# Attention scores of a one-core kernel by Strassen's seven products, with x turned by DMA

## The chip, the core and the metric

The kernel runs on one core of a Trainium2 chip. The metric is the device time of one execution in microseconds (us); the median of three runs of the kernel before is 1730.75 (1729.89 to 1730.83). The engines are called PE (TensorE, matmuls), ACT (ScalarE), DVE (VectorE), POOL (GpSimd) and SP (the engine that issues the DMAs here). "Pair" is one (image, head); there are 8 images times 4 heads, so 32 pairs.

## The reference

x has 8 images of 32 x 32 positions and 256 channels, in fp32. Attention runs over the 1024 positions of an image, with 4 heads of 256 channels each:

```
qkv = jnp.einsum('bnc,cd->bnd', xf, W_qkv)
qkv = qkv.reshape(B, -1, h, 3 * C)
q, k, v = jnp.split(qkv, 3, axis=-1)
atten = jnp.einsum('bihd,bjhd->bijh', q, k) * scale
atten = jax.nn.softmax(atten, axis=2)
res = jnp.einsum('bijh,bjhd->bihd', atten, v)
res = res.reshape(B, -1, h * C)
res = jnp.einsum('bnd,dc->bnc', res, W_out) + b_out
res = res + xf
```

## The kernel before

Per head, A = Wq Wk^T and M = Wv Wout are formed once, so a pair needs four products: q = x A, scores = q x^T, y = softmax(scores) x and out = y M. Each fp32 operand is split into a high and a low fp16 half, and each product is three fp16 matmuls (high-high, high-low, low-high, `parts()`), added up in PSUM. ACT makes the high half, and DVE (POOL for x in its natural layout) the low half by subtraction.

A pair is two halves of 512 queries, numbered f; a half is four tiles of 128 queries (`phase`, t = 0 to 3). For a tile `scores` (L377) issues twelve matmuls of 512 columns (2 key banks x 2 channel blocks x 3). DVE takes the row maximum of the 1024 scores in PSUM (L783) and makes the exp's bias (L790); ACT computes the exp twice from PSUM, once in fp32 with the row's sum (L577) and once as fp16 high half (L582); DVE subtracts the two for the low half (L711). SP then turns the tile with one DMA transpose of 2048 fp16 columns (`turn_tile`, L216) into `probs_t`. PE weighs with the tiles of the half before (`weigh`, L388, twelve 512-column matmuls at a time), and in between makes q of the next half (`q_bank`, L339; ACT copy L539, DVE low half L697) and the output of the half before last (`out_bank`, L352; DVE adds it into x_res, L731).

The order on each engine is the order in which its program is written, and semaphores tie them. x of the next image is prepared a quarter per pair: POOL copies and scales it (`prepare`, L862 to L879), PE turns it with four transposes (L450), ACT and DVE split it into `x_turn` (L533, L690). All eight images lie in SBUF in `x_res` from the start. Pair 0 is written out by itself and also holds the work on the weights and the images' maxima (`image_max`, L648); pairs 1 to 27, 28 to 30 and 31 follow.

## Time and profile before

| | |
|---|---|
| median of 3 runs | 1730.75 us |
| the profiled execution: its span, first to last instruction | 1728.1 us |
| PE busy | 1703.2 us, 99% |
| DVE busy | 1037.8 us, 60% |
| ACT busy | 772.6 us, 45% |
| POOL busy | 165.1 us, 10% |
| mean busy share of the 16 DMA engines | 45.1% |
| mean granted TensorE clock | 0.995 of full speed |

The profile is of one execution. The profiled execution's own time is not listed apart from its span; 1730.75 less 1728.1 is 2.65 us outside the first and last instruction. Busy times are sums over the span, and matmuls are pipelined, so a row's mean of one matmul (379 ns) is longer than the interval at which they follow one another; the chain of waits in order of time shows that interval. Columns of a group are "busy us, mean ns of one | idle before". DMA shares may come out slightly over 1 where transfers overlap.

### The profile page before, as it was taken

How to read it: one execution, taken by the hardware profiler on the slowest of the kernel's cores; microseconds unless marked ns; L12 is line 12 of the kernel's file. 1: busy time of each engine (PE TensorE's matmuls, PEld its weight loads, DVE VectorE, ACT ScalarE, POOL GpSimd, SP SyncE). 2: the span in 40 equal slices, each digit the busy share in tenths (PEclk: the TensorE clock that was granted, in tenths of full speed). 3: DMA queues.
4: the chain of work that ended last, by engine and by line, in shares of the span. 5: the costliest groups of instructions: out<-in, count | busy, mean ns of one | idle time of the engine just before them, and what ended most of it. 6: DMA issues, size and time to landing. Idle time of an engine off the chain costs nothing.

```text
span 1728.1 us, 27071 instructions
## 1 busy us (share of the span) xinstructions
PE 1703.2 (99%) x8692; PEld 861.7 (50%) x8692; DVE 1037.8 (60%) x1568; ACT 772.6 (45%) x1074; POOL 165.1 (10%) x186
## 2 busy tenths in 40 slices
PE   7989999999999999999999999999999999999998
PEld 4545545545445445445445445455455454454454
DVE  6965655655565565665556656556556555655554
ACT  3544444444444444444444444444444444444442
POOL 3120111100111100111000111001111001000000
PEclk8999999999999999999999999999999999999999
DMA  9444434354344434444434444445343453444443
GB/s 295 86 74 85 83 75 85 73 109 84 74 80 82 104 74 84 85 97 85 84 74 85 103 80 81 76 85 107 75 85 73 85 109 73 80 85 78 104 82 83
DMA packets 552593, 155.58 MB, mean 90 GB/s; under 512 B 532992, under 2 KB 551552, under 8 KB 552576
## 3 DMA queue, kind: packets, MB, share of 16 engines
q1 hardware_dynamic: 552576, 155.36, 45.1%
q8 instruction: 10, 0.16, 0.0%
q14 instruction: 7, 0.06, 0.0%
HBM read 12.71 MB, written 8.39 MB: 12 GB/s over the span
## 4 chain that ended last, share of the span: by engine, by line
PE 95%; DVE 3%; ACT 1%; DMA 0%; issue 0%; SPq 0%; DVEq 0%; ACTq 0%
PE ps L388 38%; PE ps L377 37%; PE ps L352 9%; PE ps L339 9%; PE ps L450 1%; DVE img_max L648 1%; DVE wqk L711 1%; DVE row_max L783 1%; DMA wqk<-in_L_conv_W_qkv_dram 0%; ACT wqk L582 0%; ACT probs L577 0%; PE ps L362 0%; PE ps L295 0%; DVE row_fac L719 0%; DVE q_t L697 0%
## 5 line engine op out<-in xcount | busy, mean ns | idle before, releaser
L377 PE MATMUL ps<-x_turn,q_t 128*128 (+1 forms) x3072 | 704.8, 379 | 0.4 <-issue 0.4
L388 PE MATMUL ps<-probs_t,x_nat 128*128 128x512 f16 x3072 | 704.2, 379 | 0.5 <-DVE y_t L704 0.3
L577 ACT ACTIVATE probs<-ps,exp_bias,exp_scale 128x1024 f32<-128x1024 f32 x256 | 308.2, 1204 | 513.3 <-DVE exp_bias L790 513.3
L377 PEld LDWEIGHTS ps<-x_turn,q_t 128*128 128x128 f16 x3072 | 300.6, 98 | 361.4 <-issue 0.6
L388 PEld LDWEIGHTS ps<-probs_t,x_nat 128*128 (+1 forms) x3072 | 300.4, 98 | 336.9 <-issue 2.2
L711 DVE TENSOR_TENSOR wqk<-probs,wqk 128x1024 f16<-128x1024 f32 x256 | 319.5, 1248 | 233.4 <-ACT wqk L582 233.4
L783 DVE TENSOR_REDUCE row_max<-ps 128x1 f32<-128x1024 f32 x256 | 312.9, 1222 | 169.1 <-PE ps L377 165.4
L582 ACT ACTIVATE wqk<-ps,exp_bias,exp_scale 128x1024 f16<-128x1024 f32 x256 | 306.6, 1198 | 0.0
L539 ACT ACTIVATE q_t<-ps 128x512 f16<-128x512 f32 x128 | 76.4, 597 | 399.8 <-PE ps L339 399.5
L339 PE MATMUL ps<-x_turn,a_w 128*128 (+1 forms) x768 | 190.0, 384 | 7.8 <-DVE q_t L697 6.2
L352 PE MATMUL ps<-m_w,y_t 128*128 (+1 forms) x1488 | 182.7, 273 | 0.0
L704 DVE SCALAR_TENSOR_TENSOR y_t<-ps,y_t 128x512 f16<-128x512 f32 x128 | 82.7, 686 | 140.8 <-ACT y_t L546 140.8
L352 PEld LDWEIGHTS ps<-m_w,y_t 128*128 128x128 f16 x1488 | 145.6, 98 | 43.3
L339 PEld LDWEIGHTS ps<-x_turn,a_w 128*128 (+1 forms) x768 | 75.7, 99 | 101.3 <-issue 13.1
L876 POOL CAST x_nat<-stage 128x512 f32 (+1 forms) x28 | 17.1, 611 | 1050.2 <-PE ps L388 1050.2
L731 DVE SCALAR_TENSOR_TENSOR x_res<-ps,row_fac,x_res 128x256 f32 (+1 forms) x248 | 108.6, 479 | 10.3 <-issue 0.4
L697 DVE SCALAR_TENSOR_TENSOR q_t<-ps,q_t 128x512 f16<-128x512 f32 x128 | 88.0, 688 | 29.6 <-ACT q_t L539 29.6
L546 ACT ACTIVATE y_t<-ps 128x512 f16<-128x512 f32 x128 | 69.9, 607 | 14.4 <-PE ps L388 14.4
L690 DVE SCALAR_TENSOR_TENSOR x_turn<-ps,x_turn 128x512 f32 (+1 forms) x32 | 21.8, 690 | 71.5 <-ACT x_turn L533 71.5
L790 DVE TENSOR_SCALAR exp_bias<-row_max,neg_scale 128x1 f32<-128x1 f32 x256 | 54.8, 214 | 8.6
L577 ACT ACTIVATION_READ_ACCUMULATOR probs<-ps,exp_bias,exp_scale 128x1 f32 x256 | 49.7, 194 | 0.0
L868 POOL TENSOR_TENSOR stage<-raw,pool_scale 128x512 f32<-128x512 f32 x28 | 29.2, 1041 | 180.3 <-PE ps L450 180.0
(68 smaller groups left out, 328.5 us busy)
## 6 DMA issues: line engine op xcount, KB each, us to landing
x_res<-in_x_dram SPq DMA_DIRECT2D x8, 1024.0 KB, 11.7
out_dram<-x_res SPq DMA_DIRECT2D x16, 512.0 KB, 3.8
probs_t<-wqk SPq DMA_TRANSPOSE x256, 4.2
wqk<-in_L_conv_W_qkv_dram SPq DMA_DIRECT2D x4, 512.0 KB, 6.5
wv<-in_L_conv_W_qkv_dram SPq DMA_DIRECT2D x2, 512.0 KB, 11.0
wo<-in_L_conv_W_out_dram SPq DMA_DIRECT2D x1, 1024.0 KB, 11.3
bias<-in_L_conv_b_out_dram SPq DMA_DIRECT2D x1, 128.0 KB, 9.5
```

What stands on the lines that cost most here:

```text
L339: mm = pe.matmul(ps[:, bank, :], lhs, rhs, start=first, stop=(c == CT - 1 and (l, r) == (1, 0)))
L352: mm = pe.matmul(ps[:, MISC_BANK, i * C:(i + 1) * C], y_t[:, l, c, q0:q0 + P], m_w[:, bass.ds(head + (r * ASIZE + c * C), C)], start=first ...
L377: mm = pe.matmul(ps[:, S_BANK + 2 * (t % 2) + j, :], q_t[:, l, c, q0:q0 + P], rhs, start=first, stop=(c == CT - 1 and (l, r) == (1, 0)))
L388: mm = pe.matmul(ps[:, Y_BANK + c, :], lhs, probs_t[:, par_group, r, j, :], start=(j == 0 and (l, r) == (0, 0)), stop=(j == JT - 1 and (l, ...
L539: act.activation(q_t[:, 0, c2, half * GROUP:(half + 1) * GROUP], ps[:, bank, :], ACT.Copy, scale=Q_DOWN).then_inc(q_high, 1)
L577: act.activation(probs[:, t % 2, :], scores_of_tile, ACT.Exp, bias=exp_bias[:, t % 2:t % 2 + 1], scale=exp_scale[:, half:half + 1], accum_ ...
L582: act.activation(probs_n[:, t % 2, 0, :], scores_of_tile, ACT.Exp, bias=exp_bias[:, t % 2:t % 2 + 1], scale=exp_scale[:, half:half + 1]).t ...
L697: dve.scalar_tensor_tensor(out=q_t[:, 1, c2, cut], in0=ps[:, bank, :], scalar=Q_DOWN, in1=q_t[:, 0, c2, cut], op0=ALU.mult, op1=ALU.subtra ...
L704: dve.scalar_tensor_tensor(out=y_t[:, 1, c, :], in0=ps[:, Y_BANK + c, :], scalar=Y_DOWN, in1=y_t[:, 0, c, :], op0=ALU.mult, op1=ALU.subtra ...
L711: dve.tensor_tensor(probs_n[:, parity, 1, :], probs[:, parity, :], probs_n[:, parity, 0, :], ALU.subtract).then_inc(probs_split, 1)
L731: dve.scalar_tensor_tensor(out=dst, in0=ps[:, MISC_BANK, i * C:(i + 1) * C], scalar=row_fac[:, half, t:t + 1], in1=dst, op0=ALU.mult, op1= ...
L783: dve.tensor_reduce(row_max[:, t % 2:t % 2 + 1], ps[:, S_BANK + 2 * (t % 2):S_BANK + 2 * (t % 2) + 2, :].rearrange("p a n -> p (a n)"), AX ...
```

## The change

The scores of a unit of 2 x 128 queries by 1024 keys are seen as a 2 x 2 by 2 x 2 block product: the queries of two tiles and the two channel blocks on one side, the channel blocks and the two key banks on the other. Seven products of Strassen's scheme (in Winograd's form) stand for the eight. Each is three matmuls of 512 columns into one of four banks (U, B, C, D). U is a running sum: after products 1, 6 and 7 ACT copies it to SBUF (`part`, u1, u2, u3), and the next product is added on top. DVE's `join` adds a copy to a bank, writes the scores to SBUF (`score`) and takes the running row maximum; four joins make a unit. The exps now read `score`. A half has two units (u = 0, 1) of two rows each.

The left operands need sums of blocks of q: ACT copies q to `q_s` in fp32, POOL makes four sums and the fp16 high half of seven blocks (`q_sums`), and DVE the low half in one operation (`q_part`). The right operands need sums of blocks of x: POOL makes them in `prepare` (`combine`), split into `t_nat`. Both x and its sums are turned by two DMA transposes of 1024 columns per pair (`turn_quarter`, counted by `x_landed`), in place of PE's transposes and their copies. `x_res` holds four images: each image's maximum is taken from a first load, and images 4 to 7 are loaded again into slots that come free. The low half of M is made by DVE in one operation instead of two on POOL.

```diff
-            def scores(k, half, t):
-                par = ((k // HEADS) % 2) * 2
-                q0 = half * GROUP + t * P
-                for j in range(2):
-                    first = True
-                    for c in range(CT):
-                        for l, r in parts():
-                            rhs = x_turn[:].rearrange("p a c n -> p (a c n)")[
-                                :, bass.ds(par * (CT * N) + ((r * CT + c) * N + j * BANK), BANK)]
-                            mm = pe.matmul(ps[:, S_BANK + 2 * (t % 2) + j, :], q_t[:, l, c, q0:q0 + P], rhs,
-                                           start=first, stop=(c == CT - 1 and (l, r) == (1, 0)))
-                            first = False
-                mm.then_inc(scores_made, 1)
...
+            def score_product(k, half, u, name, bank, left, right, begin):
+                g, n, c = right
+                for l, r in parts():
+                    mm = pe.matmul(ps[:, bank, :], q_t[:, half, l, left, u * P:(u + 1) * P],
+                                   x_blocks(k, g, r, n, c), start=(begin and (l, r) == (0, 0)),
+                                   stop=((l, r) == (1, 0)), skip_group_check=not begin)
+                mm.then_inc(product_made, 1)
...
+            def unit(k, half, u, later, last_image, last):
...
+                landed = 32 * (PAIRS - HEADS) if last_image else 32 * k
+                if u == 0:
+                    pe.wait_ge(q_split, f + 1)
+                    if not half and later:
+                        pe.wait_ge(x_landed, landed)
...
+                score_product(k, half, u, "1", U_BANK, A11, (0, 0, 0), True)
...
+                score_product(k, half, u, "2", C_BANK, A12, (0, 0, 1), True)
...
+                pe.wait_ge(copied, 3 * n + COPY["u1"])
+                score_product(k, half, u, "6", U_BANK, S2, (1, 0, 1), False)
+                if not first:
+                    pe.wait_ge(summed, 4 * (n - 1) + SUM["12"])
+                score_product(k, half, u, "5", B_BANK, S1, (1, 0, 0), True)
...
+                pe.wait_ge(copied, 3 * n + COPY["u2"])
+                score_product(k, half, u, "7", U_BANK, S3, (1, 1, 0), False)
+                if not first:
+                    pe.wait_ge(summed, 4 * (n - 1) + SUM["21"])
+                score_product(k, half, u, "4", D_BANK, A22, (1, 1, 1), True)
...
+                pe.wait_ge(summed, 4 * n + SUM["22"])
+                score_product(k, half, u, "3", B_BANK, S4, (0, 1, 1), False)
...
+            def turn_quarter(k, i, par):
+                sp.wait_ge(xn_split, HEADS + k + 1)
+                sp.sem_inc(sp_begun, 1)
+                sp.wait_ge(t_split, k + 1)
+                sp.sem_inc(sp_begun, 1)
+                for g in range(2):
+                    dst = x_turn[:, bass.ds(par * 4 + 2 * g, 2), :, :, i * P:(i + 1) * P].rearrange(
+                        "p l n c q -> p (l n c) q")
+                    if g == 0:
+                        src = x_nat[:, bass.ds(par * 4 + i, 1)].rearrange("p a l b q -> p (a l b q)")
+                    else:
+                        src = t_nat[:].rearrange("p l b q -> p (l b q)")
+                    sp.dma_start_transpose(dst, src).then_inc(x_landed, 16)
+            def turn_pair(k, i, par, later, prep):
+                turn_unit(k, 0, 0, later)
+                turn_unit(k, 0, 1, later)
+                if not later:
+                    sp.wait_ge(xn_split, HEADS)
+                    sp.wait_ge(first_summed, 4)
+                    sp.wait_ge(m_made, HEADS)
+                turn_unit(k, 1, 0, later)
+                if prep:
+                    if not later:
+                        sp.wait_ge(maxima_taken, B - FIRST)
+                    turn_quarter(k, i, par)
+                turn_unit(k, 1, 1, later)
...
+            def copy(n, name, after, slot, reader):
+                if n is not None:
+                    act.wait_ge(product_made, 7 * n + PRODUCT[after])
+                    act.wait_ge(summed, 4 * (n - 1) + SUM[reader])
+                else:
+                    act.wait_ge(product_made, PRODUCT[after])
+                act.activation(part[:, slot, :], ps[:, U_BANK, :], ACT.Copy).then_inc(copied, 1)
+            def exps(k, half, u, row):
+                n = 2 * (2 * k + half) + u
+                q = u + 2 * row
+                act.wait_ge(exp_bias_ready, 2 * n + row + 1)
+                act.wait_ge(probs_turned[row], 16 * n)
+                act.activation(probs_n[:, row, 0, :], score[:, row, :], ACT.Exp, bias=exp_bias[:, row:row + 1],
+                               scale=exp_scale[:, half:half + 1]).then_inc(probs_high, 1)
+                act.activation(score[:, row, :], score[:, row, :], ACT.Exp, bias=exp_bias[:, row:row + 1],
+                               scale=exp_scale[:, half:half + 1],
+                               accum_out=row_sum[:, half, q:q + 1]).then_inc(probs_ready, 1)
...
+            def q_part(g, par):
+                dve.wait_ge(q_high, g + 1)
+                dve.tensor_tensor(q_t[:, par, 1].rearrange("p b q -> p (b q)"),
+                                  q_s[:, 1:8, :].rearrange("p b q -> p (b q)"),
+                                  q_t[:, par, 0].rearrange("p b q -> p (b q)"),
+                                  ALU.subtract).then_inc(q_split, 1)
+            def join(n, bank, slot, row, keys, begin, out_col):
+                if begin is None:
+                    start = LOWEST
+                else:
+                    dve.wait_ge(summed, 4 * n + SUM[begin])
+                    start = row_max[:, out_col - 1:out_col]
+                dve.sem_inc(joins_begun, 1)
+                dve.tensor_tensor_reduce(score[:, row, keys * BANK:(keys + 1) * BANK], part[:, slot, :],
+                                         ps[:, bank, :], 1.0, start, ALU.add, ALU.max,
+                                         row_max[:, out_col:out_col + 1]).then_inc(summed, 1)
+            def join_11(n):
+                dve.wait_ge(probs_split, 2 * n)
+                dve.wait_ge(copied, 3 * n + COPY["u1"])
+                dve.wait_ge(product_made, 7 * n + PRODUCT["2"])
+                join(n, C_BANK, 0, 1, 0, None, 2)
+            def join_22(n):
+                dve.wait_ge(probs_split, 2 * n)
+                dve.wait_ge(copied, 3 * n + COPY["u3"])
+                join(n, B_BANK, 2, 0, 1, None, 0)
+            def join_21(n):
+                dve.wait_ge(product_made, 7 * n + PRODUCT["4"])
+                join(n, D_BANK, 2, 0, 0, "22", 1)
+            def join_12(n):
+                dve.wait_ge(product_made, 7 * n + PRODUCT["3"])
+                join(n, B_BANK, 1, 1, 1, "11", 3)
...
+            def unit(k, half, u, later, last):
+                f = 2 * k + half
...
+                if not first:
+                    before = k if u or half else k - 1
+                    finish_unit(before, n - 1)
+                    probs_part(n - 1, 0)
+                    probs_part(n - 1, 1)
+                if u == 0 and later:
+                    row_factors(k if half else k - 1, f - 1, 1 - half)
+                join_11(n)
...
+                if u == 0 and later:
+                    y_part(f - 2, 0)
+                if u == 1 and not (last and half):
+                    q_part(f + 1, 1 - half)
+                if u == 1 and later:
+                    add_out(k - 1, f - 2, half, 0)
+                join_22(n)
+                join_21(n)
...
+                bias_of(k, n, 0, "21")
+                if u == 0 and later:
+                    y_part(f - 2, 1)
...
+                if u == 1 and later:
+                    add_out(k - 1, f - 2, half, 1)
...
+            def q_sums(g, par):
+                pool.wait_ge(q_copied, 2 * g + 2)
+                a21, a11, a22, a12, s1, s2, s3, s4 = (q_s[:, i, :] for i in range(8))
+                pool.tensor_tensor(s1, a21, a22, ALU.add).then_inc(q_summed, 1)
+                pool.tensor_tensor(s3, a11, a21, ALU.subtract).then_inc(q_summed, 1)
+                pool.wait_ge(q_summed, 4 * g + 1)
+                pool.tensor_tensor(s2, s1, a11, ALU.subtract).then_inc(q_summed, 1)
+                pool.wait_ge(q_summed, 4 * g + 3)
+                pool.tensor_tensor(s4, a12, s2, ALU.subtract).then_inc(q_summed, 1)
+                pool.wait_ge(q_summed, 4 * g + 4)
+                pool.sem_inc(pool_begun, 1)
+                pool.tensor_copy(q_t[:, par, 0].rearrange("p b q -> p (b q)"),
+                                 q_s[:, 1:8, :].rearrange("p b q -> p (b q)")).then_inc(q_high, 1)
...
+            def prepare(k, later, scales, loaded):
...
                 pool.wait_ge(pool_scale_ready, k + 1)
-                pool.tensor_tensor(stage[:], raw[:], pool_scale[:].to_broadcast([P, size]),
+                pool.tensor_tensor(blocks, src, pool_scale[:, :, None].to_broadcast([P, 2, C]),
                                    ALU.mult).then_inc(stage_ready, 1)
+                pool.wait_ge(stage_ready, k + 1)
+                combine([stage[:, 4 + b, :] for b in range(4)], [stage[:, b, :] for b in range(4)],
+                        stage_summed, 4 * k)
...
+                pool.wait_ge(x_landed, 32 * k)
+                pool.sem_inc(pool_begun, 1)
+                t_hi = t_nat[:, 0].rearrange("p b q -> p (b q)")
+                pool.tensor_copy(t_hi, sums).then_inc(t_high, 1)
...
```

On PE, around the second half of pair 0 (L377 and L347 are the score products, L388 and L396 weigh, L450 turns x). Before:

```order
L377 MATMUL ps<-x_turn,q_t 128x512 x12
L339 MATMUL ps<-x_turn,a_w 128x512 x6
L388 MATMUL ps<-probs_t,x_nat 128x512 x12
L377 MATMUL ps<-x_turn,q_t 128x512 x12
L450 MATMUL ps<-ident,stage 128x128 x4
L388 MATMUL ps<-probs_t,x_nat 128x512 x12
```

On PE in the same place, the last unit of pair 0, now:

```order
L347 MATMUL ps<-x_turn,q_t 128x512 [waits copied]
L347 MATMUL ps<-x_turn,q_t 128x512 x2
L347 MATMUL ps<-x_turn,q_t 128x512 [waits summed]
L347 MATMUL ps<-x_turn,q_t 128x512 x2
L396 MATMUL ps<-probs_t,x_nat 128x512 x6
L347 MATMUL ps<-x_turn,q_t 128x512 [waits summed]
L347 MATMUL ps<-x_turn,q_t 128x512 x2
```

The blocks of twelve have become groups of three, each behind a wait for ACT's copies or DVE's joins, and the transposes are gone.

On SP, in pair 3's second half, just ahead of the loop (L224 turns probabilities, L242 x). Before:

```order
L216 DMA_TRANSPOSE probs_t<-wqk 128x16x128 [waits probs_split,y_made]
L216 DMA_TRANSPOSE probs_t<-wqk 128x16x128 [waits probs_split] x3
L236 UNCONDITIONAL_BRANCH
L236 ISA
L211 ISA [waits probs_split]
L216 DMA_TRANSPOSE probs_t<-wqk 128x16x128 [waits y_made]
```

And now:

```order
L224 DMA_TRANSPOSE probs_t<-wqk 128x16x128 [waits probs_split,y_made]
L224 DMA_TRANSPOSE probs_t<-wqk 128x16x128 [waits probs_split]
L242 DMA_TRANSPOSE x_turn<-x_nat 128x8x128 [waits xn_split,t_split]
L242 DMA_TRANSPOSE x_turn<-t_nat 128x8x128
L224 DMA_TRANSPOSE probs_t<-wqk 128x16x128 [waits probs_split] x2
L285 UNCONDITIONAL_BRANCH
```

The quarter's two transposes stand behind those of unit (k,1,0) and ahead of those of unit (k,1,1).

On DVE, in the loop's second unit of a half, now (L806 is a join and its read-out, L774 the low half of a row, L761 q_part, L793 add_out):

```order
L774 TENSOR_TENSOR wqk<-score,wqk 128x1024 [waits probs_ready]
L812 ISA
L813 ISA [waits probs_split]
L814 ISA [waits copied]
L806 ISA score,row_max<-wqk,ps 128x512 [waits product_made]
L806 ISA row_max 128x1
L760 REGISTER_ALU
L761 TENSOR_TENSOR q_t<-q_s,q_t 128x1792 [waits q_high]
L787 REGISTER_ALU [waits out_made]
L788 ISA [waits fac_ready]
L793 ISA [waits added]
L793 SCALAR_TENSOR_TENSOR x_res<-ps,row_fac,x_res 128x256
```

On DVE, a tile of the loop before (L697 was q's low half, one per bank):

```order
L719 TENSOR_SCALAR row_fac<-row_inv,res_scale 128x4
L696 REGISTER_ALU
L697 SCALAR_TENSOR_TENSOR q_t<-ps,q_t 128x512 [waits q_high]
L711 TENSOR_TENSOR wqk<-probs,wqk 128x1024 [waits probs_high]
L782 REGISTER_ALU
L783 TENSOR_REDUCE row_max<-ps 128x1 [waits scores_made]
L790 TENSOR_SCALAR exp_bias<-row_max,neg_scale 128x1 [waits max_ready]
```

q's low half waited for ACT; it now waits for POOL (q_high), and the joins of the unit stand behind it.

## Rows read from the trace of the kernel before

**Rows 1.** The page: PE's busy time, and its granted clock in 40 slices.
```profile
PE 1703.2 (99%) x8692; PEld 861.7 (50%) x8692; DVE 1037.8 (60%) x1568; ACT 772.6 (45%) x1074; POOL 165.1 (10%) x186
...
PEclk8999999999999999999999999999999999999999
```

**Rows 2.** Windows: one steady pair; busy us per engine, clock, DMA share, GB/s.
```profile
652.30:704.60 52.30, 52.30 (x270) 26.27 (x269) 31.18 (x48) 23.75 (x33) 5.17 (x6) 1.00 0.42 80
```

**Rows 3.** Chain of waits, steady part: start us, us, what.
```profile
802.24 1.29 PE ps L339 x6
803.53 2.59 PE ps L388 x12
806.12 2.59 PE ps L377 x12
808.71 1.31 PE ps L352 x12
810.02 0.44 PE ps L450 x4
```

**Rows 4.** Groups by line and form, ACT and DVE: busy us, mean ns | idle before.
```profile
L582 ACT ACTIVATE wqk<-ps,exp_bias,exp_scale 128x1024 f16<-128x1024 f32 x256 | 306.6, 1198 | 0.0
L577 ACT ACTIVATION_READ_ACCUMULATOR probs<-ps,exp_bias,exp_scale 128x1 f32 x256 | 49.7, 194 | 0.0
L539 ACT ACTIVATE q_t<-ps 128x512 f16<-128x512 f32 x128 | 76.4, 597 | 399.8 <-PE ps L339 399.5
L594 ACT ACTIVATE m_w<-wqk,cols 128x2048 f16<-128x2048 f32 x1 | 2.0, 1995 | 0.0
L704 DVE SCALAR_TENSOR_TENSOR y_t<-ps,y_t 128x512 f16<-128x512 f32 x128 | 82.7, 686 | 140.8 <-ACT y_t L546 140.8
L711 DVE TENSOR_TENSOR wqk<-probs,wqk 128x1024 f16<-128x1024 f32 x256 | 319.5, 1248 | 233.4 <-ACT wqk L582 233.4
L731 DVE SCALAR_TENSOR_TENSOR x_res<-ps,row_fac,x_res 128x256 f32 x240 | 105.1, 479 | 10.3 <-issue 0.4
L790 DVE TENSOR_SCALAR exp_bias<-row_max,neg_scale 128x1 f32<-128x1 f32 x256 | 54.8, 214 | 8.6
L653 DVE TENSOR_REDUCE head_max<-ps 128x1 f32<-128x512 f32 x4 | 2.7, 687 | 2.1 <-PE ps L295 2.1
```

**Rows 5.** The same view, POOL.
```profile
L871 POOL TENSOR_TENSOR x_res<-raw,bias 128x512 f32 x27 | 35.4, 1310 | 0.0
L876 POOL CAST x_nat<-stage 128x512 f32 x27 | 16.5, 611 | 1050.2 <-PE ps L388 1050.2
L854 POOL TENSOR_TENSOR x_res<-x_res,bias 128x2048 f32<-128x2048 f32 x1 | 4.5, 4507 | 0.0
```

**Rows 6.** Timeline, DVE and POOL side by side: start us, us, what.
```profile
800.49 1.29 DVE L704 SCALAR_TENSOR_TENSOR y_t<-ps,y_t 128x512 f16<-128x512 f32 x2 [2.08 <-ACT y_t L546]
800.95 1.16 POOL L879 TENSOR_TENSOR x_nat<-stage,x_nat 128x512 f32 x1 [0.28 <-POOL x_nat L876]
801.70 1.48 DVE L711 TENSOR_TENSOR wqk<-probs,wqk 128x1024 f16<-128x1024 f32 x1
802.65 1.00 POOL L862 COPY raw<-x_res 128x512 f32 x1 [0.55 <-POOL x_nat L879]
```

**Rows 7.** One transpose: SP's timeline, the issues' medians, windows (DMA share, GB/s last).
```profile
803.38 1.76 SPq L216 DMA_TRANSPOSE probs_t<-wqk  x1
...
probs_t<-wqk SPq DMA_TRANSPOSE x256, 4.2
...
805.00:806.00 1.00, 1.00 (x7) 0.43 (x5) 0.60 (x2) 1.00 (x3) 0.00 (x0) 1.00 1.15 215
```

**Rows 8.** Chain of waits at the start: start us, us, what.
```profile
27.91 5.02 PE ps L339 x12
...
35.05 2.59 PE ps L377 x12
...
86.67 2.66 DVE score_scale L638
```

More of the change, by code:

```diff
@@ new lines, in unit, with pair @@
+                if u == 0 and later:
+                    y_part(f - 2, 1)
+                if first:
+                    image_max(3)
+                if not later and half and u == 0:
+                    image_max(5)
+                if u == 1 and later:
+                    add_out(k - 1, f - 2, half, 1)
+            def pair(k, later, last):
+                for half in range(2):
+                    for u in range(2):
+                        unit(k, half, u, later, last)
+            pair(0, False, False)
```

917 lines of the change are left out of this document (483 added, 434 removed).

## The prediction

> **What bounds the kernel now.** I read the page first: PE is busy for 99% of the span and at the full clock in all but the first of 40 slices [rows 1]. Next a steady stretch by windows: in one pair (image, head) of 52.30 us PE works for all 52.30, DVE for 31.2, ACT for 23.8, POOL for 5.2 [rows 2]. Then the chain of waits in order of time: in the steady part it holds nothing but PE, groups of twelve 512-column matmuls at 2.59 us, six at 1.29, twelve of 256 columns at 1.31, four transposes at 0.44 [rows 3]. A 512-column matmul is thus worth 0.216 us. So every matmul removed from a pair is time gained, unless another engine or a transfer then ends later than PE. All the argument is about that "unless".
>
> **The change part by part.**
>
> *Matmuls.* A pair has eight score groups of 2.59; Strassen leaves 7/8 of them, 18.14 for 20.72: -2.59. The transposes of x go: -0.44 in the 28 pairs that prepare an image. Weighing, q and out products stay. A pair costs PE 52.30 - 3.03 = 49.27, half a pair (one group f of 512 queries, two units of 12.3) 24.64. Nothing hides this; it is certain if the order stands as it reads.
>
> *What takes over.* The unit of work is now a walk through four engines, and I lay it beside PE's own times. Terms:
> ACT: a copy of 512 columns 0.60, two in a row 1.1; the two exps of a row 1.20 each [rows 4], 2.32 together since the end of one overlaps the start of the next, and the sum of the row is ready 0.1 later. They now read SBUF. The only ACT row from SBUF is the 2048-column copy at 2.00, 0.97 ns a column against 1.17 for the exp: I keep 1.20 and let the range hold 1.05 to 1.3.
> DVE: the low half of a row of probabilities 1.23, add-out 0.44 for each of two, a bias 0.21 [rows 4]. q's low half is now one operation of 1792 columns from SBUF: 1.23 + 768 columns at about 1.05 ns = 2.0.
> A join (add two 512-column banks' worth, write, and keep the maximum) has no row. Below: the PSUM-with-SBUF operation of the same size, 0.69. Above: that and a separate reduction, 0.69 + 0.69 = 1.37 [rows 4]. It is built as an operation and a read-out of one column; ACT's read-out is 0.19 [rows 4]. I take 0.69 + 0.17 = 0.86, being nearest in form to the first row.
> POOL: an add of 512 takes 1.31, of 2048 4.51, so one of 256 about 0.73; a cast of 512 takes 0.61 and, once it may read, 0.47, so 1792 columns about 1.7 [rows 5, 6]. Four sums and the cast of q: 4.6 and waits, some 4.9. Image preparation per pair about 8. Together 18 us of 49: not a bound by itself.
>
> *The walk of one f*, in us from the start of its first unit on PE. Product 7 of unit 0 ends at 8.42; copy u3 9.06; join_22 9.96; product 4 was done at 9.07, so join_21 10.85; bias 11.2; exps of row 0 to 13.6; the two q copies to 14.7; PE starts unit 1 at 12.30 and wants copy u1 at 16.2: ACT has it at 15.2, 1.0 spare. exps of row 1 to 17.5; DVE's low half 17.6 to 18.8; join_11 19.5. POOL begins q's sums at 14.8, after DVE's low half of row 0 lets it. The cast is due at 17.6 to 17.9; if the low half of row 1 comes first the cast ends at 20.3, q_part runs 20.4 to 22.3, add_out to 23.2, join_22 to 24.05. PE arrives at product 3, which needs it, at 23.99. **Stall 0.1 per f.** In the next unit 0 row 1's exps end at 5.1, join_11 at 8 and join_22, bound by copy u3, again at 9.96 where PE wants it at 11.65: the delay does not add up from f to f.
>
> *The shared port.* In [rows 6] DVE's two-SBUF-input operation, started while POOL's ran, took 1.48 for 1.23 and ended 1.07 after POOL's; and a POOL copy behind it took 1.00, where POOL's cast of the same size takes 0.61, and ended 0.47 after it. One waits for the whole of the other. So POOL's long cast and DVE's two long subtractions of the walk stand in one another's way; the y operation, with one input in PSUM, ran beside POOL at its usual 0.69.
>
> *x by DMA.* One 2048-column transpose takes 4.2 from issue to landing; SP is held 1.76 by it, and its data move in the last 2.6 at over 210 GB/s, the DMA share at 1.1 [rows 7]: the engines are full meanwhile. The quarter's two transposes of half that size (1.3 each) are queued behind row 1's of unit (k,1,0), issued at 18.9 of the walk. Row 1's lands at 23.1, the two at 24.4 and 25.7. PE's product 1 of the next pair waits for x_landed at every pair, though the data are used only at the next image. PE is there at 24.7. **Stall 1.1 per pair**, 27 times (pairs 2 to 28). From below: nothing, if the halves overlap or row 1 comes 1 us sooner; from above 2.0. Behind that wait on PE stand all products; on SP nothing new is late, since POOL has the quarter ready at about 10 of the walk.
>
> *Start and end.* Before, the first scores start at 35.05 [rows 8]. Now q must go through POOL (4.9) and DVE (2.0) where one 0.69 step stood: 35.05 - 0.7 + 6.9, less 0.8 of the transposes left out, about 40.5, +5.5. Pair 0 stays bound by DVE's image maxima. Between pair 0 and 1 the table write of 2.66 [rows 8], stretched by POOL's work, shortens by 2.4, DVE's own m_w low half (2048 columns, 2.3) comes in, and join_12 of pair 0's last unit stands behind it: +3.5. Sum +9, within 3 and 15. At the end out_bank no longer fills PE's wait for the last transpose: +1.6. Image reloads (1 MB) and stores fall between transposes: nothing.
>
> **How the numbers follow.** Against the profiled span of 1728.1: 30 pairs, 27 x 3.03 + 3 x 2.59 = -89.6; last pair -2.6; start +9.1, end +1.6: 1646.6. Stalls 62 x 0.1 + 27 x 1.1 = 36. Span 1682.5; what lies outside the span is 2.65 (1730.75 less 1728.1): **1685 us**, own range 1660 to 1712, 2.6% below before.
>
> **The rivals.**
> *Nothing waits* (0.12). The transposes land in time and exps from SBUF are quicker: 1646.6 + 6 + 2.65 = 1655. For it: PE's slack at every other wait is 1 us or more. Against it: the landing row.
> *The join is slow* (0.16), ends slower. If it costs D more than 0.86, unit 0's two joins and one or two of unit 1 add up: stall at product 3 is 0.1 + 3D per f, while the x wait shrinks to 1.1 - D. It decides at 62(0.1 + 3D) + 27(1.1 - D) = 81.5, D = 0.29, a join of 1.14. At 1.23 (1024 columns' worth) the time is 1646.6 + 95 + 2.65 = 1745, at 1.37 about 1766. For it: two fp32 streams and a running maximum in one operation, unseen here. Against: both 512-column rows with a PSUM input show 0.69.
> The Trainium skill, Vector Engine (DVE) Microarchitecture Reference, section "Points that are easy to get wrong", says that the scalar-tensor-tensor form with two SBUF sources that are not bf16 halves its throughput, since no read port is left for the accumulator. The join has only one SBUF source; if the rule held for it, it would be this rival. The trace of before has no such operation with an accumulator, so it neither agrees nor disagrees.
> *POOL's cast takes the port first* (0.12), ends slower. The cast is due 0 to 0.3 before or after the low half of row 1. If it wins, that ends at 20.3 for 18.8, product 3 stalls 0.9 to 1.3 and the x wait is 2.0: 1646.6 + 31 x 2.2 + 27 x 2.0 + 2.65 = 1772. In one of the two halves alone it gives about 1730.
> *Mixtures* of these, 1712 to 1740 (0.13), and the forecast, 0.47.
> That the change doesn't do what it says would be a product count other than 42 matmuls per f, or PE at the lower clock in its pauses; the first is in the order, for the second the pauses look too short, and I give them nothing of their own.
>
> Chances, with 0.2% (3.5 us) as what a measurement here can tell from no change: faster 0.47 + 0.12 + 0.07 of the mixtures = 0.66; same 0.04; slower 0.16 + 0.12 + 0.02 = 0.30. The range leaves out the port rival and the dear end of the join: 1650 to 1762.
>
> **What would show it.** PE busy near 49.3 per pair and gaps in two places only: before product 1 of a new pair, ended by the x transposes, about 1.1; before product 3 of unit 1, ended by a join, about 0.1. Join plus read-out near 0.86. The pair period then is 50.5. A period of 49.3 is the first rival; joins above 1.1 the second; a low-half subtraction of 2.5 and more behind a cast the third. I would be wrong altogether if ACT, not DVE or a landing, ended PE's waits (copy u1 of unit 1 has 1.0 to spare).

## The result and the profile after

| | before | after |
|---|---|---|
| median of 4 runs each, one chip | 1730.32 us (1729.07 to 1730.83) | 1716.43 us (1713.87 to 1718.56) |
| ratio, 95% interval | | 0.992 (0.9906 to 0.9934) |
| span of the profiled execution | 1728.1 us | 1712.1 us (the execution: 1713.87) |

The kernel is faster by 0.8%, and the forecast was 1685 us, 2.6% faster. The direction holds, but two thirds of the gain are not there. The time lies 4 us outside the forecast's own range of 1660 to 1712 and within the wide one of 1650 to 1762, in the stretch that the prediction gave to mixtures of its rivals, with 0.13. Where did the gain go? The page of the kernel after, to be held against [rows 1], with the costliest PE group from its fifth part (busy, mean ns | idle before, of it ended by):

```profile
PE 1627.6 (95%) x8212; PEld 809.0 (47%) x8212; DVE 1128.2 (66%) x2249; ACT 961.6 (56%) x1434; POOL 614.9 (36%) x656
...
PEclk8989999999999999999999999999999999999999
...
L347 PE MATMUL ps<-x_turn,q_t 128*128 (+1 forms) x2688 | 654.8, 382 | 67.1 <-DMA x_turn<-t_nat 43.5
```

PE has 75.6 us less to do and takes 16.0 us less time. It is busy for 95%, no longer for 99%. The waits of the kernel after, on PE (us in total, times, longest), name the places; the last line is the weight load's, which shows waits that the matmul row hides, since the modelled end of the matmul before covers them:

```profile
PE ps L347 <- DMA x_turn<-t_nat: 43.5, 27, 2.1
PE ps L347 <- DVE row_max L806: 14.9, 6, 10.6
PE ps L347 <- DVE q_t L761: 6.0, 1, 6.0
...
PEld ps L347 <- DVE row_max L806: 32.1, 64, 11.1
```

These are the two places that the prediction named: product 1 of a new pair waits for x's transposes 27 times, and product 3 waits for a join about twice per pair (64 rows, some of them in the start). The steady pair by windows, to be read beside [rows 2]:

```profile
652.30:703.66 51.36, 49.68 (x253) 24.46 (x252) 33.92 (x68) 29.47 (x46) 19.70 (x21) 1.00 0.49 92
```

A pair takes 51.36 us at full clock. PE needs 49.27 of them. Now the timeline of the kernel after, unit (k,1,1) and the border to the next pair (start us, us, what; idle before in brackets). It is the walk of the prediction, measured:

```profile
706.45 5.45 SPq L224 DMA_TRANSPOSE probs_t<-wqk  x2
...
708.77 1.27 DVE L774 TENSOR_TENSOR wqk<-score,wqk 128x1024 f16<-128x1024 f32 x1 [2.58 <-ACT score L629]
709.13 2.45 POOL L992 CAST q_t<-q_s 128x1792 f16<-128x1792 f32 x1 [0.17 <-POOL q_s L989]
...
711.61 2.03 DVE L761 TENSOR_TENSOR q_t<-q_s,q_t 128x1792 f16<-128x1792 f32 x1 [0.49 <-POOL q_t L992]
...
712.47 1.39 SPq L242 DMA_TRANSPOSE x_turn<-x_nat  x1
...
713.55 0.87 DVE L793 SCALAR_TENSOR_TENSOR x_res<-ps,row_fac,x_res 128x256 f32 x2
...
714.00 1.26 SPq L242 DMA_TRANSPOSE x_turn<-t_nat  x1
714.34 0.67 DVE L806 CUSTOM_DVE_ANT_0 score<-wqk,ps 128x512 f32<-128x512 f32 x1
714.94 0.08 DVE L806 DVE_READ_ACCUMULATOR2_ANT row_max<- 128x1 f32 x1
715.08 0.33 PEld L347 LDWEIGHTS ps<-x_turn,q_t 128*128 128x128 f16 x3 [0.21 <-DVE row_max L806]
715.08 0.82 PE L347 MATMUL ps<-x_turn,q_t 128*128 x3
715.22 0.75 DVE L806 CUSTOM_DVE_ANT_0 score<-wqk,ps,row_max 128x512 f32<-128x512 f32 x1 [0.20 <-DVE row_max L806]
...
717.49 1.47 PE L347 MATMUL ps<-x_turn,q_t 128*128 x6 [1.58 <-DMA x_turn<-t_nat]
```

Read it from the top. The low half of row 1 ends at 710.04. SP then issues row 1's own transpose (done by 711.9), then x's two at 712.47 and at 714.00. Ahead of the first there are 0.57 and ahead of the second 0.14 in which SP issues nothing: its waits and register work. The second lands some 3.1 us after its issue (median below), and PE starts at 717.49. Three matmuls of 0.216 from 715.08 are through at 715.73, so PE stood for 1.76 us; the bracket says 1.58, since ends of matmuls are modelled. At product 3 it stood for 0.10: twelve matmuls of 0.109 from 713.67 are through at 714.98. In the pair's first half this stall is 0.20, by the same reckoning. The other chain is in the same rows: POOL's cast is due at 709.13, stands behind DVE's low half and takes 2.45, DVE waits 0.49 for it, and product 3 starts behind the join's read-out.

The new rows, groups by line and form of the kernel after (they answer to [rows 4 and 5]), and the transposes' median time to landing:

```profile
L806 DVE CUSTOM_DVE_ANT_0 score<-wqk,ps 128x512 f32<-128x512 f32 x256 | 175.3, 685 | 110.7 <-ACT wqk L620 68.2 <-DVE wqk L774 23.5 <-issue 17.9
L806 DVE CUSTOM_DVE_ANT_0 score<-wqk,ps,row_max 128x512 f32<-128x512 f32 x256 | 191.0, 746 | 70.5 <-PE ps L347 44.1 <-DVE row_max L806 22.8 <-issue 1.4
L806 DVE DVE_READ_ACCUMULATOR2_ANT row_max<- 128x1 f32 x512 | 42.2, 82 | 0.0
L761 DVE TENSOR_TENSOR q_t<-q_s,q_t 128x1792 f16<-128x1792 f32 x64 | 129.9, 2030 | 34.8 <-POOL q_t L992 34.8
L627 ACT ACTIVATE wqk<-score,exp_bias,exp_scale 128x1024 f16<-128x1024 f32 x256 | 316.8, 1237 | 367.5 <-DVE exp_bias L834 367.5
L992 POOL CAST q_t<-q_s 128x1792 f16<-128x1792 f32 x64 | 155.2, 2425 | 10.7 <-POOL q_s L989 10.7
...
x_turn<-x_nat SPq DMA_TRANSPOSE x28, 3.4
x_turn<-t_nat SPq DMA_TRANSPOSE x28, 3.1
```

At the start, the longest pause of all, on PE's and POOL's timeline:

```profile
86.14 0.61 POOL L1050 CAST x_nat<-stage 128x512 f16<-128x512 f32 x1 [20.04 <-DVE img_max L737]
...
91.18 1.68 POOL L992 CAST q_t<-q_s 128x1792 f16<-128x1792 f32 x1 [0.17 <-POOL q_s L989]
...
95.58 1.46 PE L347 MATMUL ps<-x_turn,q_t 128*128 128x512 f16 x3 [10.57 <-DVE row_max L806]
```

and the windows around it (columns as in [rows 2]; the clock is third from the end):

```profile
90.00:95.00 5.00, 0.00 (x0) 0.00 (x0) 2.11 (x2) 0.00 (x0) 2.61 (x3) 0.50 0.49 92
95.00:100.00 5.00, 4.42 (x11) 1.68 (x12) 4.30 (x21) 3.26 (x4) 0.00 (x0) 0.50 0.00 0
100.00:105.00 5.00, 4.40 (x19) 1.86 (x18) 4.60 (x11) 1.89 (x3) 0.00 (x0) 0.90 0.00 0
```

POOL, in order, waits 20 us in `prepare(0)` for five image maxima of DVE, with the q sums of pair 1 queued behind it. q_part needs those, and the join that product 3 waits for stands behind q_part. PE stands still meanwhile, and from 90 to 100 the granted clock is 0.50, the lower level of 1.2 GHz, though PE works again from 95.58; then 0.90, and 1.00 afterwards.

### The profile page after: what moved, and what is told of

It reads as the page before. It is cut to its first block and busy times, and to the rows that moved or that the text cites. A ratio compares the mean times of both kernels' runs of the same rounds, so it can differ in the third digit from the quotient of the medians.

```text
span 1712.1 us, 31295 instructions
## 1 busy us (share of the span) xinstructions
PE 1627.6 (95%) x8212; PEld 809.0 (47%) x8212; DVE 1128.2 (66%) x2249; ACT 961.6 (56%) x1434; POOL 614.9 (36%) x656
## 5 line engine op out<-in xcount | busy, mean ns | idle before, releaser
L347 PE MATMUL ps<-x_turn,q_t 128*128 (+1 forms) x2688 | 654.8, 382 | 67.1 <-DMA x_turn<-t_nat 43.5
L396 PE MATMUL ps<-probs_t,x_nat 128*128 128x512 f16 x3072 | 715.1, 379 | 1.1 <-DMA probs_t<-wqk 1.0
L774 DVE TENSOR_TENSOR wqk<-score,wqk 128x1024 f16<-128x1024 f32 x256 | 329.8, 1288 | 312.7 <-ACT score L629 312.5
L627 ACT ACTIVATE wqk<-score,exp_bias,exp_scale 128x1024 f16<-128x1024 f32 x256 | 316.8, 1237 | 367.5 <-DVE exp_bias L834 367.5
L396 PEld LDWEIGHTS ps<-probs_t,x_nat 128*128 (+1 forms) x3072 | 300.6, 98 | 351.4 <-issue 3.3
L347 PEld LDWEIGHTS ps<-x_turn,q_t 128*128 128x128 f16 x2688 | 258.0, 98 | 395.1 <-issue 70.7
L620 ACT ACTIVATE wqk<-ps 128x512 f32<-128x512 f32 x384 | 226.2, 589 | 333.8 <-PE ps L347 333.6
L629 ACT ACTIVATE score<-score,exp_bias,exp_scale 128x1024 f32<-128x1024 f32 x256 | 314.6, 1229 | 0.0
L806 DVE CUSTOM_DVE_ANT_0 score<-wqk,ps 128x512 f32<-128x512 f32 x256 | 175.3, 685 | 110.7 <-ACT wqk L620 68.2
L806 DVE CUSTOM_DVE_ANT_0 score<-wqk,ps,row_max 128x512 f32<-128x512 f32 x256 | 191.0, 746 | 70.5 <-PE ps L347 44.1
L992 POOL CAST q_t<-q_s 128x1792 f16<-128x1792 f32 x64 | 155.2, 2425 | 10.7 <-POOL q_s L989 10.7
L761 DVE TENSOR_TENSOR q_t<-q_s,q_t 128x1792 f16<-128x1792 f32 x64 | 129.9, 2030 | 34.8 <-POOL q_t L992 34.8
L793 DVE SCALAR_TENSOR_TENSOR x_res<-ps,row_fac,x_res 128x256 f32 (+1 forms) x248 | 108.2, 478 | 1.7 <-PE ps L373 0.6
L768 DVE SCALAR_TENSOR_TENSOR y_t<-ps,y_t 128x512 f16<-128x512 f32 x128 | 87.4, 683 | 10.7 <-ACT y_t L612 10.7
L1027 POOL TENSOR_TENSOR stage<-x_res,pool_scale 128x512 f32<-128x512 f32 x28 | 67.7, 2416 | 9.8 <-POOL pool_scale L1024 9.7
L607 ACT ACTIVATE q_s<-ps 128x512 f32<-128x512 f32 x128 | 67.8, 578 | 2.6 <-PE ps L361 2.6
```

Source lines behind the costliest of these rows:

```text
L347: mm = pe.matmul(ps[:, bank, :], q_t[:, half, l, left, u * P:(u + 1) * P], x_blocks(k, g, r, n, c), start=(begin and (l, r) == (0, 0)), st ...
L396: mm = pe.matmul(ps[:, Y_BANK + c, :], lhs, probs_t[:, half_of, r, j, :], start=(j == 0 and (l, r) == (0, 0)), stop=(j == JT - 1 and (l, r ...
L620: act.activation(part[:, slot, :], ps[:, U_BANK, :], ACT.Copy).then_inc(copied, 1)
L627: act.activation(probs_n[:, row, 0, :], score[:, row, :], ACT.Exp, bias=exp_bias[:, row:row + 1], scale=exp_scale[:, half:half + 1]).then_ ...
L629: act.activation(score[:, row, :], score[:, row, :], ACT.Exp, bias=exp_bias[:, row:row + 1], scale=exp_scale[:, half:half + 1], accum_out= ...
L761: dve.tensor_tensor(q_t[:, par, 1].rearrange("p b q -> p (b q)"), q_s[:, 1:8, :].rearrange("p b q -> p (b q)"), q_t[:, par, 0].rearrange(" ...
```

## The experiments

The theory after this reading: the kernel is still bound by PE, and its lost time is the sum of waits at three places, of which the wait for x, a requirement of order and not of data, is by far the largest. Rivals: that the removed wait only uncovers the next one, or that these gaps are shadows of a cycle through joins, exps and transposes which is as long as the pair. Times are medians; the kernel before ran beside them, at 1729.12, 1729.60 and 1729.48 us in the three sets, against 1730.32 above, so sets can be compared to about 1 us, and after counts as 1716.4.

**1. x's landing asked for once per image.** PE waits for x_landed only at the border of an image, where the data are used (and for none in the first image's pairs, which get a loop of their own; the rest of the edit is left out here).

```diff
-                    if not half and later:
-                        pe.wait_ge(x_landed, landed)
+                    if not half and later and not first_image:
+                        pe.wait_ge(x_landed, landed if last_image else 32 * HEADS * (k // HEADS))
```

> PE's wait for x_landed before product 1 stands only at the first pair of an image (7 times in place of 27); SP's queue is as in the changed kernel. Theory (the wait is a place in the queue, and needless in 3 pairs of 4): 20 waits of 1.6 to 1.8 us go, 1716 less 32 to 36, so 1680 to 1684 us, and no other wait of PE grows. Rival (the wait only covers the next one, copy u1 or a join): under half of it goes, 1700 us or more, and a wait on ACT or DVE appears in the pairs without it.

Measured: **1683.46 us**, ratio 0.9735 (0.9719 to 0.9751). The waits of this kernel:

```profile
PE ps L347 <- DMA x_turn<-t_nat: 10.7, 7, 1.7
```

Seven waits are left, and 33.0 us are gained for 32.8 taken from this row. The wait was real time on PE, and nothing of its size took its place.

**2. x's transposes issued earlier.** SP issues the quarter ahead of unit (k,1,0)'s two transposes, not behind them; PE's wait stays.

```diff
+                if prep and later:
+                    turn_quarter(k, i, par)
                 turn_unit(k, 1, 0, later)
-                if prep:
-                    if not later:
-                        sp.wait_ge(maxima_taken, B - FIRST)
+                if prep and not later:
+                    sp.wait_ge(maxima_taken, B - FIRST)
                     turn_quarter(k, i, par)
```

> SP issues the quarter's two transposes of x ahead of the probabilities of unit (k,1,0), some 4 to 9 us earlier, in all pairs after pair 0; PE's wait is kept at every pair. Theory: all 27 waits go, 43 to 48 us, so 1668 to 1673 us. Rival (the 56 added transposes cost by their traffic, not by their place): the transposes of probabilities now land late instead, and the time is 1690 us or more.

Measured: **1674.12 us**, ratio 0.968 (0.9664 to 0.9696), 1 us above the range that was expected of it. SP's timeline of this kernel, one pair:

```profile
729.98 4.31 SPq L224 DMA_TRANSPOSE probs_t<-wqk  x2
735.71 1.24 SPq L242 DMA_TRANSPOSE x_turn<-x_nat  x1
737.10 1.26 SPq L242 DMA_TRANSPOSE x_turn<-t_nat  x1
740.54 5.46 SPq L224 DMA_TRANSPOSE probs_t<-wqk  x2
```

No PE row waits for x_turn<-t_nat any more, and the rival on traffic falls: the same 56 transposes run. x's data were ready in time all along (in the timeline of after POOL's last operation on x_nat ends at 701.19, and SP issues its transpose at 712.47); they stood in a queue behind a transpose that was late. Apart from these two SP issues nothing from 734.3 to 740.5, so the move delays nobody. The gain is 42.3 us, where 27 waits of 1.76 are 47.5. Run 5 shows where the rest went.

**3. The join ahead of the first add into x_res.**

```diff
+                join_22(n)
                 if u == 1 and later:
                     add_out(k - 1, f - 2, half, 0)
-                join_22(n)
                 join_21(n)
```

> DVE does join_22 of a half's second unit ahead of the first add_out (0.87 us) in place of behind it. Theory (product 3 waits 0.2 us for join_22 in each half, since q_part and add_out stand ahead): these waits go, 31 x 0.36 = 11 us, so 1705 us. Rival (add_out is hidden anyway or the landing of x swallows what is won, since its wait is counted from the probabilities): 1713 to 1717 us, with the x wait longer by what product 3 gains.

Measured: **1711.20 us**, ratio 0.9895 (0.9878 to 0.9911), between the two expectations. Its waits (the first row PE's, the second the weight load's):

```profile
PE ps L347 <- DMA x_turn<-t_nat: 47.2, 27, 2.2
...
PEld ps L347 <- DVE row_max L806: 15.8, 5, 11.1
```

Of the 64 rows at product 3 five are left, and the wait for x has grown by 3.7 us. A pair has two such stalls. The one in its first half, 0.20, was won (28 times, 5.6 us). The one in its second half, 0.10, lies just ahead of the wait for x, whose end is set by row 1's low half and SP, and not by PE: PE comes earlier and waits longer.

**4. Pair 0: q's sums ahead of POOL's wait for the maxima.**

```diff
                 else:
+                    between()
                     pool.wait_ge(maxima_taken, B - FIRST - 1)
...
+                    prepare(k, later, scales, loaded, lambda: q_sums(2 * k + 2, 0))
```

> In pair 0 POOL makes the sums of q ahead of its wait for five image maxima, not behind. Theory (in pair 0 the last product 3 waits 10.6 us since POOL's q sums stand behind that wait): the wait shrinks by 3 to 4 us and what PE loses at its lower clock behind it by up to 1 us more, so 1711 to 1713 us. Rival (DVE's two maxima are what it waits for): no change, 1715 to 1718 us.

Measured: **1713.75 us**, ratio 0.9911 (0.9895 to 0.9928), between the two expectations. The pause is now this one:

```profile
92.83 1.46 PE L347 MATMUL ps<-x_turn,q_t 128*128 128x512 f16 x3 [6.89 <-DVE row_max L806]
```

3.7 us of the pause are gone, 2.7 of the time. The intervals of this ratio and of after's overlap, so the time alone does not prove the gain; the pause in the trace does, and on top of two other edits (run 5) the same edit gives 2.9. POOL's order was the first cause. What is left of the pause is, as I read it, DVE's own order: in this trace two image maxima of 2.28 and q_part of 2.02 stand between join_11 and join_22. No run moves them.

**5. Edits 2 and 3 together, and all three.**

> As the run with all three edits, but without pair 0's. It splits the sum. Theory: what the later wait for x swallowed of the gain of the join's edit (alone it gave 5.2 us of 11) is given in full now that this wait is gone: 1674.1 - 11 = 1663, range 1660 to 1665. Rival: the swallowed half was lost to something else (the adds to x, now later): 1668 to 1670.

> Three edits together: SP issues the quarter's two transposes ahead of row 1's (1674.1 us when alone), VectorE's join of the block 22 stands ahead of the first add to x (1711.2 when alone, against 1716.4), and in pair 0 GpSimd makes q's sums ahead of its wait for the image maxima (1713.8 alone). Theory: TensorE is the bound and each of these waits lies on it by itself. With the wait for x gone, the 0.36 us of product 3 per pair is no longer swallowed by it: 31 x 0.36 = 11 us less, and pair 0's edit gives its 3 to 4 us: 1674 - 11 - 3 = 1660, range 1657 to 1664. Rival: joining earlier only moves VectorE's adds later, and other waits (the next low half, so x; or the banks of the head's result) take the gain as they took half of it when the edit was alone: 1667 to 1672.

Measured: edits 2 and 3 **1657.15 us**, ratio 0.958 (0.9566 to 0.9595); all three **1654.25 us**, 0.9563 (0.955 to 0.9576). Both beat their theories' ranges, the second being the fastest kernel of this study. The timeline of PE with edits 2 and 3, the same group half a pair apart:

```profile
705.21 2.11 PE L348 MATMUL ps<-x_turn,q_t 128*128 x9
...
729.84 2.11 PE L348 MATMUL ps<-x_turn,q_t 128*128 x9
```

24.63 us, with no bracket between them: the 24.64 of the prediction. The join's edit alone gave 5.2 us, and on top of edit 2 it gives 17.0, or 0.55 per pair, though a pair of after loses only 0.30 at product 3. PE's timeline of run 2, at the middle of a pair and at the border to the next, has both parts:

```profile
722.91 1.47 PE L374 MATMUL ps<-m_w,y_t 128*128 x12
724.43 2.12 PE L348 MATMUL ps<-x_turn,q_t 128*128 x9
...
747.76 1.47 PE L374 MATMUL ps<-m_w,y_t 128*128 x12
749.17 2.36 PE L348 MATMUL ps<-x_turn,q_t 128*128 x9
```

Twelve matmuls take 1.31, so product 3 waits 0.21 and 0.10, just as in after: it does not wait longer. But the nine matmuls behind it (products 3, 1 and 2) take 2.36 at the border, for 2.11 elsewhere. Their starts in the trace put the 0.24 ahead of product 1 of the new pair. No other engine ends this wait: in it stand PE's own instructions at the end of the loop over pairs, a compare-and-branch of 0.21 and register instructions, which begin with product 3 (749.17) and end 0.05 ahead of product 1 (750.06). While PE waits for the join they cannot run ahead. At the middle of a pair, where no loop ends, the longer stall of 0.21 is followed by nothing; and in this run, where the join is in time, the branch begins 0.6 us ahead of product 3 and the 0.24 is gone. In after the same 0.24 lay inside the wait for x. So it is the part of 47.5 that run 2 did not show (26 times 0.24 are 6.2), and 0.30 + 0.24 is the 0.55 that the join's edit gives behind run 2. 42.3 + 17.0 = 59.3 us is the price of both waits in either order.

**6. q's cast on ACT.** POOL's cast of seven blocks (2.45 us behind DVE, 1.68 alone) is made by ACT, ahead of copy u3 in the second unit; POOL keeps the four sums.

```diff
+            def q_cast(g, par):
+                act.wait_ge(q_summed, 4 * g + 4)
+                act.activation(q_t[:, par, 0].rearrange("p b q -> p (b q)"),
+                               q_s[:, 1:8, :].rearrange("p b q -> p (b q)"), ACT.Copy).then_inc(q_high, 1)
...
+                if u == 1 and not (last and half):
+                    q_cast(f + 1, 1 - half)
                 copy(m, "u3", "7", 2, "21")
```

> One edit against the changed kernel: the high half of q's sums, which GpSimd makes in 2.45 us behind VectorE's row-1 low half (1.68 where it is alone), is made by ScalarE in the second unit of each half, ahead of the copy u3. Theory: product 3 waits since VectorE's q_part stands behind GpSimd's cast and the cast behind VectorE's low half at the port that the two share; without the cast q_part begins some 1.3 us earlier, the joins too, and product 3's wait of 0.18 us per half is gone: 11 us on TensorE, of which the wait for x gives back about half, as in the run with the join first: 1708 to 1712, and the product-3 gaps are not in the trace. Rival: ScalarE's added 1.2 us push the copy u3, so the join waits for it instead: no gain or a loss, 1716 to 1730.

> The quarter's transposes ahead of row 1's (1674.1 alone), and q's high half on ScalarE instead of GpSimd. Theory: with no wait for x behind it the cast's removal gives its whole 0.36 us per pair: 1663, range 1660 to 1666, the same as by the join's order, since both only take the join out of the way of product 3. Rival: ScalarE's 1.2 us more per half push the copy u3 or the exps: 1674 or above.

Measured: alone **1710.31 us**, ratio 0.9891 (0.9875 to 0.9906); on top of edit 2 **1658.84 us**, 0.9592 (0.9577 to 0.9607), 1 us better than its range. The timeline of the first of them:

```profile
708.72 1.27 DVE L781 TENSOR_TENSOR wqk<-score,wqk 128x1024 f16<-128x1024 f32 x1 [2.58 <-ACT score L634]
709.06 1.70 ACT L624 ACTIVATE q_t<-q_s 128x1792 f16<-128x1792 f32 x1
...
710.98 2.02 DVE L768 TENSOR_TENSOR q_t<-q_s,q_t 128x1792 f16<-128x1792 f32 x1
```

ACT's cast runs beside DVE's low half, which takes its 1.27 as before; q_part begins 0.58 earlier behind the low half and waits for nothing. A quite different edit thus gives nearly the same as the join's order (5.2 and 17.0 us there, 6.1 and 15.3 here), which is what the common cause asks for: what stands between the low half and join_22 on DVE. The Trainium skill, SBUF — State Buffer, section "Who interferes with whom", has it that a VectorE instruction with two SBUF inputs contends with a GpSimd instruction that reads SBUF, that the shared port pair is an exclusive lock, and that the order of issue decides who is blocked. Rows 708.77 and 709.13 of after agree (DVE began first, and the cast ends 1.54 after the low half, near its 1.68 alone, and not 2.45).

**7. A dearer join.** Behind every join from pair 1 on, DVE does one operation on 128 columns that nobody reads, in the kernel after and in that with edits 2 and 3.

```diff
                                          row_max[:, out_col:out_col + 1]).then_inc(summed, 1)
+                if longer:
+                    dve.tensor_scalar(spread[:, out_col, :], ones[:], 1.0, None, ALU.mult)
```

> Against the changed kernel (1716.4 us), from pair 1 on VectorE does one more operation behind every join, on 128 columns that nobody reads (0.29 us in its row, the next operation starts 0.20 behind it). It measures what a dearer join would cost, which was the rival on the slow side. The prediction's formula: three joins' worth stand ahead of product 3 in each half, 62 x 3 x 0.2 = 37, less 27 x 0.2 of the wait for x: 1716 + 32 = 1748. Theory from the trace of the changed kernel: VectorE idles 0.49 us ahead of q_part (for GpSimd's cast) and 0.2 between the two joins of row 0, which take up most of it; what is left is a later bias and so a later row 1, 0.2 to 0.4 for each half: 62 x 0.3 = 19, so 1728 to 1741.

> The same operation behind every join, on the kernel with the quarter's transposes first and the join of block 22 ahead of the add (1657.2 us, where TensorE shows no wait in the steady part). Theory: moving the join took 0.87 us out of its way where 0.28 was missing, so about 0.6 is to spare at product 3, and each half hides the added 0.2 to 0.6: 1657 to 1661. Rival: without slack in the cycle from joins over the bias, the exps and the low half back to the joins, every half grows by 0.2 to 0.4: 1669 to 1682.

Measured: on the kernel after **1718.26 us**, +1.8, ratio 0.9936 (0.9919 to 0.9953), an interval that overlaps that of after; on the kernel with edits 2 and 3 **1666.80 us**, +9.6, ratio 0.9637 (0.9621 to 0.9654). All expectations missed: both for the first were too dear, by 10 us and by 30, and the second lies between the two. DVE's timeline of the first shows why:

```profile
712.28 0.69 DVE L806 CUSTOM_DVE_ANT_0 score<-wqk,ps 128x512 f32<-128x512 f32 x1 [0.38 <-DVE wqk L774]
...
712.89 0.63 DVE L810 TENSOR_SCALAR spread<-ones 128x128 f32<-128x128 f32 x1
713.47 2.02 DVE L761 TENSOR_TENSOR q_t<-q_s,q_t 128x1792 f16<-128x1792 f32 x1
...
716.80 0.22 DVE L810 TENSOR_SCALAR spread<-ones 128x128 f32<-128x128 f32 x1
717.07 0.75 DVE L806 CUSTOM_DVE_ANT_0 score<-wqk,ps,row_max 128x512 f32<-128x512 f32 x1
```

The added operation lies in time in which DVE waited anyway: ahead of q_part for the cast (0.49 in after, row 711.61; none here), and between the joins of row 0 for the first one's maximum (0.20, row 715.22; none here). Work on the engine that PE waits for costs next to nothing while it fits a gap of that engine: product 3 waits 0.18 at the end of a pair for 0.10, and 0.20 as before in the middle. In the faster kernel the same work costs 0.31 per pair, and PE's waits there name a new one:

```profile
PE ps L348 <- ACT wqk L621: 7.6, 26, 2.0
```

That is ACT's copy of the running sum. By PE's timeline product 6 of the first unit of a pair waits for copy u1, at most once per pair and not in every one to the same length; the prediction had looked at the same copy in the second unit, with 1.0 to spare there. That later joins make the bias, the exps and so this copy late is how I read the order on ACT; no run splits it. The added operation delays only what stands behind a join, not the join's own result, so this run prices a dearer join from below.

Not tried: one of x's two transposes alone, which would tell its landing apart from the queue ahead of it, and their issue from another engine's queue.

## Why the prediction was right or wrong

The signs were right, and the two places of the steady waits; the sizes were not. The ledger of the span, 1682.5 forecast and 1712.1 measured:

| term | forecast | measured |
|---|---|---|
| PE's own work of a pair | 49.27 | 49.26 (two halves of 24.63, run 5) |
| wait for x, 27 pairs | 1.1 each, 29.7 | 1.76 each, 47.5: +17.8 |
| product 3, 31 pairs | 0.2 each, 6.2 | 0.10 + 0.20 = 0.30 each, 9.3: +3.1 |
| start and end together | +10.7 | the remainder, +8.7 more |

*What PE does in a pair*, -3.03: right to 0.01, once nothing is in its way.

**The step that failed is the wait for x.** The mechanism was right, its size was not. The prediction put the wait at 1.1 per pair, where 1.76 were measured. In the trace the low half ends 6.74 into the second unit (at 710.04, the unit's first product being at 703.3), 0.24 later than forecast. From there to the landing of x's second transpose (714.00 and 3.1) it is 7.1 for 6.9, so that the reckoning of the queue by landings, 1.3 for each of the two behind, held within 0.2. From the landing to PE's first matmul it is another 0.35, which the prediction had at nothing: PE's own register instructions stand there, and it is 0.35 in 26 of the 27 pairs. The three make the 0.8 by which PE is released late; the forecast's own walk, 25.7 less 24.7, was 1.0. That is little in 25 us, and 18 us in all, as it recurs 27 times in a difference of two large numbers. The bound from above, 2.0, was good. What I missed is what runs 1 and 2 show: PE asks for x before it uses it, the quarter is ready long before, SP issues nothing for some 6 us, and so the term is one of order. A cost with ends of 0 and 2.0 per pair (54 us) deserved a wider range than 1660 to 1712 around the forecast.

*Product 3*, 0.1 per f: the mechanism (low half, then cast, then q_part, then the add, then join_22) is the one of the timeline, link by link; runs 3 and 6 break it at two different links and gain the same. Its size was short by 0.1 per pair, and what its removal gives is not its size: removed first 5.2 us, removed second 17.0, since the branch of 0.24 behind it goes too. The low half took the port first, as the forecast had it and the port rival had not: at 708.77 against 709.13. The cast came 0.36 too late to win, and the prediction could not place it to better than 0.3 before or after: that this rival stayed away is in part luck.

*The join*, 0.86: 0.685 or 0.746 with the starting maximum, and 0.08 for the read-out (mostly covered), so 0.69 to 0.83. The first row was the nearest indeed. The rule on scalar-tensor-tensor that the prediction takes from the Trainium skill, Vector Engine (DVE) Microarchitecture Reference, section "Points that are easy to get wrong", is one for two SBUF sources; the join has one in PSUM, and no run here shows the rule. 685 ns is what [rows 4] show for an operation of this size. The slow-join rival falls by these rows. Its price, "3D per f", looks too dear as well: run 7 loads DVE behind every join with 0.2, for which that formula has 32 us, and finds 1.8. It was counted as if DVE had no gaps. That run delays what stands behind a join and not its result, so it does not settle the price.

*Exps from SBUF*: 1.24 and 1.23, within the 1.05 to 1.3 allowed, not quicker than from PSUM.

*Nothing waits*, 1655 us: not this kernel. Run 5's 1654.25 looks like that rival, but the agreement is luck. The sum without any stall is 1646.6 + 2.65 = 1649.3, and the kernel with edits 2 and 3, in whose steady part nothing waits, takes 1657.15: 7.9 more, which is the start and the end. The rival's 1655 holds 6 for stalls that it says are not there, and 1654.25 holds the edit in pair 0. So the steady sum was right, and the error is in the stalls, the start and the end.

*Start*: the first score matmul of pair 2 begins at 139.52 before and at 152.64 after. Pair 1 saves 3.03 by then and the wait for x adds 2.2, so the start is some 14 us longer, for 9.1 forecast. The +3.5 for the passage from pair 0 to pair 1 does not follow from the terms named with it (2.4 less, 2.3 and a join more make about 0.8), and the pause there is what was missed. q through POOL and DVE before the first product was near (PE waits 6.0 for q_t; first product at 38.57 for 40.5). "Pair 0 stays bound by DVE's image maxima" was true and not read to its end: POOL waits for them too, and q's sums stand behind that. The prediction walked through POOL's steady order and not through its order in pair 0. Part is the clock: the rows above show it at half for the 5 us behind the pause. I had called the pauses too short for that; in the steady part they are (1.00 throughout a pair with 1.76 of wait), at the start not. The kernel before has such a stretch too, in its windows:

```profile
90.00:95.00 5.00, 0.45 (x2) 0.18 (x3) 4.27 (x8) 1.16 (x2) 3.31 (x2) 0.55 0.31 59
```

so the slower clock itself is not new; it lasts longer.

*End*: from the first score matmul of pair 31 to the end it is 73.27 before and 75.23 after, 2.0 more, where the forecast's -2.6, 1.6 and 0.2 make 0.8 less. PE's last waits (0.92 for a join, 0.56 and 0.98) are most of it; I have not split this further.

## What to carry to other kernels

Where a change takes 6% of the bound engine's work away, ask of each wait that is then near whether it is one of data or of order: this one asked for data up to three pairs early, behind a late transfer in the same queue, and moving two lines won three times what the change itself had. Price a queued transfer by its landing, measured from the event that releases the queue, and add what the waiting engine needs from there to its next operation, 0.35 here. And test edits in pairs: a stall just ahead of a longer wait gives back nothing until that wait is gone, and then it can be worth more than its own rows say, since it also holds up the engine's own branch at the end of a loop.

## What the runs showed that I had not expected

- A wait can hide others: inside x's wait of 1.76 lay 0.24 us of PE's own branch and register instructions at the end of the loop over pairs. They cost nothing when PE's instructions run ahead (run 5) and 0.24 when a stall just before holds them back (run 2).
- Halving a DMA transpose saves less than half of it: SP is held 1.39 and 1.26 us for 1024 columns against 1.76 for 2048 [rows 7], and landing takes 3.4 and 3.1 against 4.2.
- An add with running maximum over 512 fp32 columns, one source in PSUM, costs 685 ns, and a maximum to start from costs 61 ns more; the joins of row 0 have 0.2 us between them, in which another short operation fits for next to nothing (run 7).
- A small VectorE operation on one SBUF input, 0.22 us elsewhere, took 0.63 while POOL's cast ran (run 7, at 712.89): it ended behind the cast. The row of POOL in the same kernel:

```profile
710.99 2.45 POOL L994 CAST q_t<-q_s 128x1792 f16<-128x1792 f32 x1 [0.17 <-POOL q_s L991]
```

The cast is over at 713.44, the small operation at 713.52.
